# A language-model layer on one core: 3-gram index alone, first expert product one body earlier, expert weights split in two places

### What is the reference?

```python
# encoder: byte embedding, and the mean of six n-gram embeddings (n = 3..8)
for i, n in enumerate((3, 4, 5, 6, 7, 8)):
    idx = (sum(bytes[j] * 256.0**j for j in range(n)) % 25000)      # float32 hash
    acc[:, :s - n + 1] += ngram_emb[i][idx] / n * sigmoid(ngram_gates[i])
h = concat([byte_emb[bytes], acc / 6]) @ W_enc.T + b_enc
# attention on layernorm(h): q, k through a Taylor feature map, causal sums
h = h + (num / den) @ Wo.T
# experts on x = layernorm(h), all 2048 tokens in one list
probs = softmax(x @ Wr, axis=0)               # over the tokens
vals, idx = top_k(probs.T, 1024)              # per expert
hid = gelu(x[idx] @ W1[e] + b1[e])            # 128 -> 512
output[idx] += vals * (hid @ W2[e] + b2[e])   # 512 -> 128
```

### What was edited?

The hash computes the 3-gram index in a group of its own, reads the integer windows directly, and adds the row offset and the correction in two steps; the gather of sequence 1's first 3-gram column goes between the groups. The first hidden product and its GELU move from the last body into the one before, and the following products each move one place ahead; two product steps of the expert stage thus join the tail. The PSUM banks of the hidden products and of the output are exchanged, with the waits that belong to them. VectorE makes the weight remainders of experts 0 and 1 in the last two bodies instead of at the front, sequence 5's second root goes from ScalarE to GpSimd (LATE), and ScalarE rounds the two weight matrices of later experts at two places of a unit.

```diff
-HASH_GROUPS = (((0, 2), (12, 0)), ((2, NG), (38, 25, 12, 0)))
+HASH_GROUPS = (((0, 1), (0,)), ((1, 2), (12, 0)), ((2, NG), (38, 25, 12, 0)))
-LATE = BATCH - 2
+LATE = BATCH - 3
...
-        ps_hid = [psum[:, 2 * pair:2 * pair + 2, :].rearrange("p b t -> p (b t)") for pair in (0, 3)]
-        ps_out = psum[:, 4:6, :].rearrange("p b t -> p (b t)")
+        ps_hid = [psum[:, 2 * pair:2 * pair + 2, :].rearrange("p b t -> p (b t)") for pair in (2, 0)]
+        ps_out = psum[:, 6:8, :].rearrange("p b t -> p (b t)")
...
             for group, ((first, end), _) in enumerate(HASH_GROUPS):
+                if group == len(HASH_GROUPS) - 1:
+                    gather(1, 0, 0)
                 pool.wait_ge(s["index_ready"], group + 1)
...
                 if n + 1 < BATCH:
                     copy_sums(n + 1)
-                else:
-                    act.wait_ge(s["in_ffn"], 48)
-                    gelu(0, 0)
                 if n >= 2:
                     x2_copies(n - 2)
-                if n + 1 == BATCH:
-                    high_hidden(0, 0)
                 square(n, 2)
...
                 square(n, 3)
+                if n + 2 == BATCH:
+                    act.wait_ge(s["in_ffn"], 48)
+                    gelu(0, 0)
                 if n + 1 < BATCH:
                     xt_copy(n + 1)
...
                 if n + 1 < BATCH:
                     qk_copies(n + 1)
+                    if n + 2 == BATCH:
+                        high_hidden(0, 0)
                 else:
                     gelu(0, 1)
+                    high_hidden(0, 1)
                 o_copy(n)
...
+                if urgent:
+                    high_weights(change)
                 gelu(u, 2)
                 high_hidden(u, 2)
...
+                if urgent:
+                    high_weights_2(change)
+                elif change is not None:
+                    high_weights(change)
                 gelu(u, 3)
                 high_hidden(u, 3)
+                if change is not None and not urgent:
+                    high_weights_2(change)
...
-            V.tensor_copy(win[:], win_i[:]).then_inc(link.sem, 1)
-            V.tensor_copy(hsum[:, 0, :], win[:, :, 0]).then_inc(link.sem, 1)
...
-                V.tensor_scalar(neg, rem, 0.0, float(VOCAB), ALU.is_lt, ALU.mult).then_inc(link.sem, 1)
+                V.tensor_scalar(neg, rem, 0.0, float(VOCAB), ALU.is_lt, ALU.mult)
+                V.tensor_tensor(q, rem, row0[:, :, first:end], ALU.add).then_inc(link.sem, 1)
...
+                V.tensor_tensor(index[:, :, first:end], q, neg, ALU.add).then_inc(s["index_ready"], 1)
...
                 onehots(0)
-                low_weights(0)
-                low_weights(1)
...
                 weigh(n, 1)
+                if n >= BATCH - 2:
+                    low_weights(n - (BATCH - 2))
                 if n:
                     divide(n - 1)
...
                 scores(n, 0)
                 if n + 1 < BATCH:
                     sum_rows(n + 1)
+                else:
+                    hidden(0, 1)
                 if n >= 2:
                     transpose_x2(n - 2)
-                if n + 1 == BATCH:
-                    hidden(0, 0)
...
                     transpose_y(n - 1)
+                if n + 2 == BATCH:
+                    hidden(0, 0)
                 attend(n, 0)
...
                 else:
-                    hidden(0, 1)
+                    hidden(0, 2)
                 attend(n, 1)
...
+                output(0, 0)
                 transpose_x2(BATCH - 2)
                 transpose_o(BATCH - 1)
-                hidden(0, 2)
+                hidden(0, 3)
                 router(BATCH - 2)
                 transpose_y(BATCH - 1)
-                output(0, 0)
+                output(0, 1)
                 output_project(BATCH - 1)
-                hidden(0, 3)
-                output(0, 1)
-                transpose_x2(BATCH - 1)
                 hidden(1, 0)
                 output(0, 2)
+                transpose_x2(BATCH - 1)
+                hidden(1, 1)
+                output(0, 3)
                 router(BATCH - 1)
```

More of the change, by code:

```diff
@@ L95, in lm_layer @@
         win_i = sb("win_i", [P, TILES, WINDOW], I32)
-        win = sb("win", [P, TILES, WINDOW])
         gate = sb("gate", [P, NG])
@@ L218, in ps_log @@
         def ps_log(n):
-            return psum[0:EXPERTS, 3 if n == BATCH - 1 else 2, 0:SEQ]
-        ps_hid = [psum[:, 2 * pair:2 * pair + 2, :].rearrange("p b t -> p (b t)") for pair in (0, 3)]
-        ps_out = psum[:, 4:6, :].rearrange("p b t -> p (b t)")
+            return psum[0:EXPERTS, 0 if n < BATCH - 3 else 3 if n == BATCH - 1 else 2, 0:SEQ]
+        ps_hid = [psum[:, 2 * pair:2 * pair + 2, :].rearrange("p b t -> p (b t)") for pair in (2, 0)]
+        ps_out = psum[:, 6:8, :].rearrange("p b t -> p (b t)")
         ps_key = psum[:, 3, 0:TILES * EXPERTS]
@@ L231, in lm_layer @@
         ps_ahead = psum[:, 2, SEQ + 6:SEQ + 7]
-        ps_final = [psum[:, bank, :] for bank in (2, 3, 0, 1)]
+        ps_final = [psum[:, bank, :] for bank in (2, 3, 4, 5)]
         def sem_set(*names):
@@ L385, in _, with gather @@
                            allow_small_or_imprecise_dtypes=True).then_inc(s["masks"], 1)
+            def gather(n, row_group, k):
+                a = ROW_GROUPS[row_group][0]
+                nc.gpsimd.indirect_dma_start(
+                    rows[:, n % 2, a * NG + k, :], None, table,
+                    bass.IndirectOffsetOnAxis(ap=index[:, n * HALVES + a, k:k + 1], axis=0))\
+                    .then_inc(rows_landed[n % 2][row_group], 16)
             for group, ((first, end), _) in enumerate(HASH_GROUPS):
+                if group == len(HASH_GROUPS) - 1:
+                    gather(1, 0, 0)
                 pool.wait_ge(s["index_ready"], group + 1)
@@ L390, in _ @@
                     for k in range(max(first, low), min(end, high)):
[L391 to L394, removed]
+                        gather(0, row_group, k)
             for n in range(1, BATCH):
@@ L399, in _ @@
                     for k in range(low, high):
[L400 to L403, removed]
+                        if n > 1 or row_group or k:
+                            gather(n, row_group, k)
             def low_weights(e):
@@ L515, in high_weights, with high_weights_2 @@
                     .then_inc(s["whi_ready"], 1)
+            def high_weights_2(e):
+                par = e % 2
                 nc.scalar.activation(w2_hi[:, par, :, :], w2_in[:, par, :, :], ACT.Copy)\
@@ L581, in tail_only @@
             def tail_only():
-                high_hidden(0, 1)
+                gelu(0, 2)
                 x2_copies(BATCH - 2)
+                high_hidden(0, 2)
                 yt_copy(BATCH - 1)
-                gelu(0, 2)
                 log_copy(BATCH - 2)
-                high_hidden(0, 2)
                 gelu(0, 3)
+                high_hidden(0, 3)
+                gelu(1, 0)
                 x2_copies(BATCH - 1)
-                high_hidden(0, 3)
+                high_hidden(1, 0)
+                gelu(1, 1)
                 log_copy(BATCH - 1)
+                high_hidden(1, 1)
             def key_exp():
@@ L601, in _ @@
                 high_weights(e)
+                high_weights_2(e)
             steps(front_only, body, tail_only)
             for u in range(1, UNITS):
-                gelu(u, 0)
-                high_hidden(u, 0)
-                gelu(u, 1)
+                if u > 1:
+                    gelu(u, 0)
+                    high_hidden(u, 0)
+                    gelu(u, 1)
                 if u <= HELD_UNITS:
                     hold(u - 1)
[L610 to L613, removed]
+                if u > 1:
+                    high_hidden(u, 1)
+                e, c = UNIT_ORDER[u - 1]
+                change = e + 2 if c == PARTS - 1 and e + 2 < EXPERTS else None
+                urgent = change is not None and UNIT_ORDER[u + 1] == (change, 0)
+                if urgent:
+                    high_weights(change)
                 gelu(u, 2)
@@ L627, in _ @@
             dve.wait_ge(s["in_windows"], 16)
-            V.tensor_copy(win[:], win_i[:]).then_inc(link.sem, 1)
-            dve.wait_ge(link.sem, link.next())
-            V.tensor_copy(hsum[:, 0, :], win[:, :, 0]).then_inc(link.sem, 1)
-            dve.wait_ge(link.sem, link.next())
             summed = 0
@@ L634, in _ @@
                 for j in range(summed + 1, NGRAMS[end - 1]):
-                    V.scalar_tensor_tensor(out=hsum[:, j, :], in0=win[:, :, j], scalar=256.0 ** j,
-                                           in1=hsum[:, j - 1, :], op0=ALU.mult, op1=ALU.add)\
+                    V.scalar_tensor_tensor(out=hsum[:, j, :], in0=win_i[:, :, j], scalar=256.0 ** j,
+                                           in1=hsum[:, j - 1, :] if j > 1 else win_i[:, :, 0],
+                                           op0=ALU.mult, op1=ALU.add)\
                         .then_inc(link.sem, 1)
@@ L651, in _ @@
                     h = rem
```

(47 more changed lines are left out.)

### What did one profiled run look like?

The page is one execution under the profiler, slowest core; times in us unless marked ns, Lnnn a source line. Parts: engine busy times, 40 slices in busy tenths (PEclk is TensorE's granted clock), DMA queues, the critical chain, the costliest instruction groups (busy, mean ns, idle before and its releaser), DMA issues.

```text
span 354.4 us, 5040 instructions
## 1 busy us (share of the span) xinstructions
PE 291.2 (82%) x1781; PEld 226.4 (64%) x1781; DVE 244.6 (69%) x637; ACT 215.8 (61%) x286; POOL 126.2 (36%) x147
## 2 busy tenths in 40 slices
PE   0056967877778687788999999999999999999994
PEld 0054746656565465555777767877777787778772
DVE  5912352764847666556467888988687899898876
ACT  1203351544536344844799889888897887887770
POOL 6777777777777771001000113011040040400000
PEclk9997896999999999969999999999999999999998
DMA  6561211212212120000000012002565050300003
GB/s 124 172 156 52 54 52 52 54 45 54 55 52 54 52 54 2 2 2 0 0 2 0 1 59 61 0 2 61 216 264 179 0 237 0 118 3 0 2 22 96
DMA packets 13690, 21.35 MB, mean 60 GB/s; under 512 B 2849, under 2 KB 10018, under 8 KB 12578
## 3 DMA queue, kind: packets, MB, share of 16 engines
q1 hardware_dynamic: 10594, 14.74, 12.6%
q0 software_dynamic: 3072, 6.30, 7.0%
HBM read 19.92 MB, written 1.11 MB: 59 GB/s over the span
## 4 chain that ended last, share of the span: by engine, by line
PE 43%; POOL 27%; DVE 12%; issue 10%; ACT 5%; DMA 1%; ACTq 0%; DVEq 0%
POOL arena L400 23%; PE psum L1143 13%; PE psum L1145 12%; PE psum L1144 12%; DVE hid_lo L833 4%; POOL arena L391 4%; DVE hits L874 3%; ACT hid_hi L571 2%; ACT hid L563 1%; PE psum L1101 1%; DVE base L870 1%; DMA arena<-in_table,index 1%; PE psum L1124 1%; DVE acc L947 1%; DMA win_i<-in_windows 1%
## 5 line engine op out<-in xcount | busy, mean ns | idle before, releaser
L833 DVE TENSOR_TENSOR hid_lo<-hid,hid_hi 128x1024 fp32r<-128x1024 f32 x64 | 81.1, 1272 | 19.1 <-ACT hid_hi L571 18.6
L400 POOL DMA_INDIRECT arena<-in_table,index x84 | 82.5, 982 | 25.6 <-issue 25.6
L563 ACT ACTIVATE hid<-psum,b 128x1024 f32<-128x1024 f32 x64 | 71.2, 1113 | 30.1 <-PE psum L1145 29.7
L571 ACT ACTIVATE hid_hi<-hid 128x1024 fp32r<-128x1024 f32 x64 | 67.8, 1060 | 1.7
L1143 PE MATMUL psum<-hid_hi,w_hi 128*128 128x512 f32 x128 | 52.1, 407 | 3.9 <-DVE hid_lo L833 3.1
L409 POOL TENSOR_TENSOR w_lo<-w_in,w_hi 128x512 fp32r<-128x512 f32 x6 | 11.7, 1956 | 120.7 <-ACT w_hi L514 120.7
L1143 PE MATMUL psum<-x_hi,w_hi 128*128 128x512 f32 x128 | 51.7, 404 | 0.0
L1145 PE MATMUL psum<-x_lo,w_hi 128*128 128x512 f32 x128 | 50.4, 394 | 0.0
L1144 PE MATMUL psum<-x_hi,w_lo 128*128 128x512 f32 x128 | 50.3, 393 | 0.0
L1145 PE MATMUL psum<-hid_lo,w_hi 128*128 128x512 f32 x128 | 50.0, 391 | 0.0
L1144 PE MATMUL psum<-hid_hi,w_lo 128*128 128x512 f32 x128 | 50.0, 390 | 0.0
(11 more groups left out here) (169 smaller groups left out, 415.8 us busy)
## 6 DMA issues: line engine op xcount, KB each, us to landing
w_bc<-weights_scratch SPq DMA_DIRECT2D x8, 1024.0 KB, 5.6
w_in<-in_w SPq DMA_DIRECT2D x16, 256.0 KB, 3.2
arena<-in_table,index POOLq DMA_INDIRECT x96, 2.6
out<-w_bc SPq DMA_DIRECT2D x4, 256.0 KB, 2.3
w_bc<-in_x_flat SPq DMA_DIRECT2D x1, 512.0 KB, 5.7
win_i<-in_windows SPq DMA_DIRECT2D x1, 64.0 KB, 2.0
encb<-in_enc_byte_t SPq DMA_DIRECT2D x1, 64.0 KB
encn<-in_enc_ngram_t SPq DMA_DIRECT2D x1, 64.0 KB
```

Of the source, the lines that this page charges most:

```text
L400: nc.gpsimd.indirect_dma_start(rows[:, n % 2, a * NG + k, :], None, table, bass.IndirectOffsetOnAxis(ap=index[:, n * HALVES + a, k:k + 1], ...
L563: nc.scalar.activation(hid[:, g % HID_SLOTS, :], ps_hid[g % 2], ACT.Gelu, bias=b1[:, UNIT_ORDER[u][0], f:f + 1]).then_inc(s["hid_ready"], 1)
L571: nc.scalar.activation(hid_hi[:, f, :], hid[:, g % HID_SLOTS, :], ACT.Copy)\
L833: V.tensor_tensor(hid_lo[:, f, :], hid[:, g % HID_SLOTS, :], hid_hi[:, f, :].bitcast(F32), ALU.subtract).then_inc(s["low_ready"], 1)
```

### How long did it take before?

| | before |
|---|---|
| median of 3 runs | 354.52 us (354.0 to 357.24) |
| profiled execution | 356.11 us, its span 354.4 us |
| mean granted clock of TensorE | 0.968 |
| busy: TensorE, VectorE, ScalarE, GpSimd | 291.2, 244.6, 215.8, 126.2 us |

### What happened to the run time?

Run time went down by 1.5%.

The changed kernel takes 350.27 us (median of 4 runs, 347.97 to 351.28); the kernel before took 354.26 beside it. The ratio on record, which is not that of the two medians, is 0.9854, 95% interval 0.9813 to 0.9895: faster by 1.5%. The profiled execution took 351.28 us, the longest of the four, with a span of 349.5; its mean granted clock is 0.960, against 0.968 before.

The account below looks back on a forecast made before the run. Bounds: GpSimd's gather queue to about 130 us, TensorE from 180, neither full between. Terms 0.9 + 1.5 - 1 + 2 + 2.3 = 5.7 us, taken as 5: predicted 349.5 us, range 346.5 to 353.

Parts of the forecast that it names:

- The early product: Last two bodies and full stage: first product and GELU one body earlier; gains 1.5, 2 and 2.3 us.
- having the table load and first GELU out of the last body: ScalarE, last body: table load, GELU and copy move one body earlier, still delaying scores and squares 1.9 us; net 1.5 us.
- the second product filling an idle stretch: TensorE, 150 to 160 us: second product, whose GELU waited 4.70 us, comes before the empty stretch and fills it; 2 us.
- one more product leaving the full stage: TensorE, fully busy late windows: one more product of six matmuls leaves the stage; gain 2.3 us.
- The remainders: VectorE, last body: two subtractions of the second expert, now placed there, give back 1 us.
- The index: Opening: about seven chained operations drop out, first gather 1.4 us earlier, last index group 0.5 us late; gain 0.9 us.
- all on the path: GpSimd's gather queue, bounding until about 130 us: the index's whole 0.9 us gain counts toward the kernel's time.
- The parted weights: ScalarE: rounding at two places moves waits worth 0.3 us at most; left out of the sum.

### Why the time came out as forecast though several steps were wrong

The main cause of the gain is the early first product: with it alone the kernel took 350.68 us against 355.42 before. The change as made is no better, 350.27, because it also moved VectorE's weight remainders of two experts from the front into the last two bodies, and in the traces that cost what its other two parts brought. With the remainders back at the front and all else kept it took 347.39 us. The forecast was 349.5 us, in a range of 346.5 to 353; the time lies in it, but errors of opposite sign cancelled.

**The early product: right in direction and nearly in total, wrong in its terms.** The prediction gave 1.5 us to having the table load and first GELU out of the last body, 2 us to the second product filling an idle stretch, and 2.3 us to one more product leaving the full stage: 5.8. Alone it started the fourth hidden product of the second unit (an expert and 1024 tokens) 5.55 us earlier (173.26 against 178.81). The first term is borne out: TensorE's wait ahead of the last body's first router product shrank from 2.34 to 1.12 us. But a product of six matmuls is not worth 2.3 us, which is six times their mean duration of 0.39 us: matmuls overlap, and in the trace they start 0.23 us apart, so a product is worth 1.4 us, and two of them left the units. The prediction gave the clock no term of its own: before, TensorE had idled from 147.6 to 149.9 us and then ran at half speed until about 157; with the product alone 150 to 160 ran at 1.00. In the change as made that low stretch came back (0.66), so the step "comes before the empty stretch and fills it" did not hold there.

**The remainders: VectorE's price right, load and clock missed.** This is the step that failed. The prediction counted VectorE's subtractions of the second expert in the last body at 1 us and gave those of the first expert no term. In the traces their move cost 4.67 us at the second unit (176.27 against 171.60 with them at the front); by the medians it was 2.9 us. The profiled executions were the longest of the one kernel and the shortest of the other, and the intervals of the two ratios, 0.9813 to 0.9895 and 0.9722 to 0.9844, overlap by a little, so the size is uncertain and the traces carry the sign. The 1 us for VectorE was right: with the clock at 1.00, TensorE's wait ahead of that router product was 2.33 us with the subtractions in front of it (with the useless products of the next paragraph) and 1.12 without. So late subtractions gave back just what the table load and GELU had cost there, and the wait stayed as it was before (2.32 against 2.34).

The rest is load and clock. The end of the first expert's subtraction frees its input buffer, so the sync engine starts the next weight load at 128.50 us, beside the last gather. The last rows then took 3.57 us from issue to use, 2.53 with the remainders at the front; TensorE, which had little to do from 126 us on, waited 2.28 us and dropped to half clock for nearly seven microseconds. With that load held back until the row sums were done the clock stayed at 1.00 there and the time was 348.36 us; but TensorE was also busier ahead of those rows in that trace, so it supports the load as the cause without proving it. With the wait filled by 24 useless products, the load left where it was, the clock stayed up in both stretches and the time was 348.6 us. This shows what the clock cost. From the use of the last rows to the third square (ScalarE's third squaring of the scores in the second to last body) took 5.93 us in the changed kernel and 3.34 with filler: 2.6 us for the first fall. From there to the fourth hidden product of the second unit took 39.39 and 36.67: 2.7 us for the second fall.

The Trainium skill, page "TensorE: Matmul & The Clock Gate", section "What's actually happening", says of this that "the default state is throttled, and activity releases the throttle"; the kernel with the useless products agrees, with 1.00 in place of 0.66.

**The index: right at the source, wrong on the way.** The prediction gave the first gather 1.4 us and took 0.5 off for the last index group. The gather started 1.46 us earlier (4.86 against 6.32) and nothing was taken off. It then called the 0.9 us "all on the path". In the kernel as changed none of the lead was left at 136.9 us: the low clock spent 2.6 us there. With the remainders at the front the new index groups brought TensorE's end 1.81 us forward. The trace had a second lead that the prediction did not see: one gather of 3.03 us, beside the remainders at the front, against 0.95 for most.

```profile
16.89 3.03 POOL L391 DMA_INDIRECT arena<-in_table,index  x1 [0.30 <-issue]
```

The move of the remainders took it away.

**The parted weights: left out, and wrongly.** The prediction held them to 0.3 us at most. Put back in one place, they lengthened the units by 1.8 us in the trace (170.85 against 169.06) and the time to 351.91 us, 1.6 more than with the parting, though the intervals overlap. What it takes away showed in the page before: the costliest group of TensorE had 3.9 us idle ahead of the first output pass, 3.1 of it for VectorE's remainder.

As a sum from the traces: about -5.5 for the product, -1.8 for the index, -1.8 for the parted weights and +4.7 for the late remainders make -4.4; TensorE's last instruction came 4.84 us earlier. How much of the early product's gain is the missing fall of the clock was not tried by itself. An estimate comes from the stretch between the third square and the fourth hidden product of the second unit. It took 42.06 us before, 39.39 in the changed kernel, which has the same wait and the same fall, 36.67 with the filler and 35.47 with the early product alone: about 2.7 us for the two products, 2.7 for the clock and 1.2 for the shorter wait. (Its last rows were used 1.05 us later than before in that execution, so 5.55 of the 6.6 us show.) Why the second fall stays away with filler in the first wait alone is open.

### What carries over to other kernels?

When work moves into another engine's idle time, ask what its end releases: here a subtraction freed a buffer, the buffer started a load, the load started beside a gather whose rows then came 1 us later, and TensorE's clock fell. Count a chain of overlapping matmuls by the distance of their starts, not by their mean duration. Where TensorE waits beside a stretch at half clock, an experiment with filler tells the price of the clock apart from that of the wait.

### What did the runs show of the hardware?

In the changed kernel the granted clock of TensorE fell to 0.5 (1.2 GHz) just after 130 us, behind 0.62 us of work in 126 to 128 and 0.67 in 128 to 130, and came back at about 137. A second fall came in the last body, behind 0.56 us of work in 148 to 150. With 24 useless products in the waits for the last rows neither fall came, although TensorE had only 0.72 and 0.95 us of work in 146 to 150. With expert 2's weight load held back the first did not come and the second did, behind 0.03 us in 146 to 148. So a wait alone does not tell whether the clock falls: in the last body TensorE paused 2.32 us in the changed kernel and 2.33 us in the one with the useless products, and the clock fell in the first alone.

A gather issued by GpSimd took 2.8 to 3.3 us in every trace that had VectorE's four subtractions of two SBUF inputs at 16.4 to 19.1 us, and 0.94 in the changed kernel, which had none there. Expert weights were also loaded from 17.7 to 17.9 us on in the former, and the two were not separated. In the changed kernel the gather at 127.38 us, beside two such subtractions, took 1.30 us only. The Trainium skill, page "SBUF — State Buffer", section "SBUF: two separate sides", names a port pair that VectorE and GpSimd share under an exclusive lock, which a VectorE operation with two SBUF inputs takes against a GpSimd operation that reads SBUF. No run here shows whether that pair lengthened the gathers.
